# A transformer layer on eight cores: the first normalisation's scale and shift folded into the q, k and v weights and their biases

**Profiler page.** The page is one execution under the profiler, slowest core; times in us unless marked ns, Lnnn a source line. Parts: engine busy times, 40 slices in busy tenths (PEclk is TensorE's granted clock), DMA queues, the critical chain, the costliest instruction groups (busy, mean ns, idle before and its releaser), DMA issues.

```text
span 512.6 us, 6575 instructions; the slowest of 8 cores (503.6 to 512.6 us)
## 1 busy us (share of the span) xinstructions
PE 466.6 (91%) x2424; PEld 302.5 (59%) x2424; DVE 320.4 (63%) x534; ACT 227.8 (44%) x424; POOL 170.9 (33%) x143
## 2 busy tenths in 40 slices
PE   0689899999969699999999999999999977999997
PEld 0378687787757455544554445543343676888885
DVE  7459457878837587656776577644940749445333
ACT  1463424424310166555665476567775447232110
POOL 7210000001000067776676676778670100000000
PEclk9869899999998899999999999999999989999999
DMA  7928897945059411225044200008103960000002
GB/s 185 337 96 191 254 281 211 285 156 142 1 155 213 107 29 45 53 62 124 3 98 107 59 6 5 18 1 255 36 0 100 252 243 1 1 1 0 0 2 82
DMA packets 29016, 53.79 MB, mean 105 GB/s; under 512 B 2920, under 2 KB 2984, under 8 KB 28984
## 3 DMA queue, kind: packets, MB, share of 16 engines
q1 hardware_dynamic: 28984, 53.37, 37.9%
HBM read 41.72 MB, written 11.56 MB: 104 GB/s over the span
## 4 chain that ended last, share of the span: by engine, by line
PE 72%; DVE 12%; DMA 6%; ACT 3%; POOL 3%; issue 3%; SPq 0%; POOLq 0%; ACTq 0%; DVEq 0%
PE bank L597 13%; PE bank L555 11%; PE bank L672 10%; PE bank L663 10%; PE bank L814 9%; PE bank L800 7%; PE bank L682 5%; DVE mpart L1052 3%; POOL pair L341 3%; DMA k_dram<-st 2%; DMA qs<-mrow 2%; DMA ks<-k_dram 2%; PE bank L528 1%; ACT prob L932 1%; PE bank L629 1%
## 5 line engine op out<-in xcount | busy, mean ns | idle before, releaser
L1052 DVE TENSOR_REDUCE mpart<-bank 128x1 f32<-128x512 f32 x256 | 160.7, 682 | 72.7 <-PE bank L555 71.9
L341 POOL TENSOR_TENSOR pair<-prob 128x512 f32<-128x512 f32 x112 | 147.0, 1341 | 111.1 <-ACT prob L932 110.9
L932 ACT ACTIVATE prob<-bank 128x512 f32<-128x512 f32 x256 | 132.6, 616 | 83.9 <-PE bank L663 83.1
L555 PE MATMUL bank<-ks,qs 96*128 96x512 f32 x256 | 108.7, 433 | 9.9 <-DMA qs<-mrow 4.4
L663 PE MATMUL bank<-qs,ks 97*128 97x512 f32 x256 | 93.2, 413 | 1.0 <-ACT prob L932 0.6
L555 PEld LDWEIGHTS bank<-ks,qs 96*128 96x128 f32 x256 | 49.1, 193 | 55.0 <-issue 20.0
L672 PE MATMUL bank<-prob,vs 128*32 128x512 f32 x512 | 63.0, 598 | 0.7 <-ACT prob L932 0.5
L663 PEld LDWEIGHTS bank<-qs,ks 97*128 97x128 f32 x256 | 48.5, 192 | 23.0 <-ACT prob L932 12.1
L502 POOL TENSOR_TENSOR rstd<-var_eps,minus_half 128x1 f32<-128x1 f32 x20 | 11.5, 573 | 121.3 <-DVE var_eps L1011 121.3
L913 ACT ACTIVATE st<-bank,cols 128x512 fp32r<-128x512 f32 x20 | 13.8, 689 | 43.9 <-PE bank L597 36.9
L800 PE MATMUL bank<-h_hi,w_hi 128*128 128x512 f32 (+1 forms) x80 | 28.7, 359 | 4.0 <-DVE h_lo L1232 3.6
(11 more groups left out here) (131 smaller groups left out, 682.6 us busy)
## 6 DMA issues: line engine op xcount, KB each, us to landing
ks<-k_dram SPq DMA_DIRECT2D x48, 256.0 KB, 7.7
k_dram<-st SPq DMA_DIRECT2D x16, 512.0 KB, 7.0
w_raw<-in_fc_w SPq DMA_DIRECT2D x8, 1024.0 KB, 13.1
ada<-in_ada_w SPq DMA_DIRECT2D x6, 1024.0 KB, 11.9
x_in<-in_x SPq DMA_DIRECT2D x8, 512.0 KB, 8.8
qs<-q_dram SPq DMA_DIRECT2D x12, 256.0 KB, 7.6
q_dram<-st SPq DMA_DIRECT2D x4, 512.0 KB, 7.9
wk_raw<-in_qkv_w SPq DMA_DIRECT2D x2, 512.0 KB, 14.0
```

The costliest lines, as they stand in the source:

```text
L341: engine.tensor_tensor(pair[pair_slot(s, p)][:, j, :], prob[2 * p % RING][:, j, :], prob[(2 * p + 1) % RING][:, j, :], ALU.add).then_inc(p ...
L555: nc.tensor.matmul(mx_ps[n % NBANK][:, :], qs[s % 3][0:STACK, j, q * P:(q + 1) * P], ks[s % 2][0:STACK, j, c * CH:(c + 1) * CH], start=Tru ...
L932: nc.scalar.activation(prob[kt % RING][:, j, :], score_bank(HG * n + j)[:, :], ACT.Exp, scale=SCALE).then_inc(exp_done, 1)
L1052: nc.vector.tensor_reduce(mpart[:, jq, c:c + 1], mx_ps[n % NBANK][:, :], AX_X, ALU.max).then_inc(mx_free, 1)
```

**Starting point.**

| quantity | before |
|---|---|
| median of three executions | 516.33 us (515.85 to 519.38) |
| the profiled execution's own time | 514.38 us |
| its span, slowest core | 512.6 us (cores 503.6 to 512.6) |
| TensorE busy, over the span | 466.6 us (91%) |
| VectorE, ScalarE, GpSimd busy | 320.4, 227.8, 170.9 us |
| 9 to 20 us: TensorE busy, DMA share | 7.62 us, 0.96 |
| 20 to 29.5 us: TensorE busy, granted clock | 2.25 us, 0.58 |
| 36.5 to 55 us: TensorE busy, granted clock | 16.64 us, 1.00 |
| 55 to 88 us: TensorE busy | 33.00 us |

**Computes.**

```python
ssg = jax.nn.silu(c) @ ada_w + ada_b
msa_shift, msa_scale, msa_gate, mlp_shift, mlp_scale, mlp_gate = jnp.split(ssg, 6, axis=-1)
def modulate(h, shift, scale):
    return h * (1.0 + scale[:, None, :]) + shift[:, None, :]
h = modulate(_layernorm(x, ln1_w, ln1_b), msa_shift, msa_scale)
qkv = h @ qkv_w + qkv_b
q, k, v = jnp.split(qkv, 3, axis=-1)
...
attn = jax.nn.softmax(scores, axis=-1)
...
x = x + msa_gate[:, None, :] * a
h = modulate(_layernorm(x, ln2_w, ln2_b), mlp_shift, mlp_scale)
h = jax.nn.gelu(h @ fc1_w + fc1_b, approximate=True)
...
```

**Modification.** The scale mod_w is no longer applied to h but to the rows of wk, wq and wv, as they are rounded (upper part on ScalarE, lower part on VectorE in one operation). The shift mod_b goes through the raw weights into three bias vectors qkv_b: four products with a 32-column operand and four one-column products turn each into columns on TensorE (early_bias, early_columns). The turned tiles are rounded straight from PSUM, on ScalarE (hi) and VectorE (lo); h32 is gone. Piece 1 of ada (scale) is loaded and used ahead of piece 0, and piece 0 is loaded after wk and the next x. GpSimd's memset of the row of ones in ks0 is replaced by two small DMAs from the tile `ones`.

```diff
             load_x(0)
-            load_ada(0)
             load_ada(1)
             load_wk(0)
+            load_wk(1)
             load_x(1)
-            load_wk(1)
+            load_ada(0)
...
+            sp.wait_ge(consts_set, 2)
+            for n in range(2):
+                sp.dma_start(ks[0][STACK:STACK + 1, 2 * n:2 * n + 2, :].bitcast(F32).rearrange("o j (q p) -> o (j q) p", p=HD), ones[:, :]).then_inc(ones_set, 16)
...
-            nc.gpsimd.memset(ks[0][STACK:STACK + 1, :, :].bitcast(F32), 1.0).then_inc(ones_set, 1)
-            pool.wait_ge(ones_set, 1)
...
-                nc.gpsimd.tensor_tensor(w_lo[0][:, k:k + 2, :], w_raw[0][:, k:k + 2, :], w_hi[0][:, k:k + 2, :].bitcast(F32), ALU.subtract).then_inc(wk_lo_done, 1)
...
+            def row_parts(dst, vec, mat, sem_):
+                for k in range(KT):
+                    last = nc.tensor.matmul(dst[k * HD:(k + 1) * HD, :], vec[:, k, :], mat[:, k, :], start=True, stop=True)
+                last.then_inc(sem_, 1)
...
+            def early_bias(at, n):
+                pe.wait_ge(part_done, at)
+                pe.wait_ge(b_rep_done, 1)
+                if n >= 1:
+                    pe.wait_ge(w_loaded[n], 16)
+                row_parts(mx_ps[0], mod_b_rep, w_raw[n], part_full)
...
+            early_ada(0, 1)
+            pe.wait_ge(pick_done, KT)
+            early_columns(0)
...
+            pe.wait_ge(hT_done, 2)
+            for k in range(KT):
+                pe.wait_ge(wk_lo_done, k + 1)
+                for u in range(2):
+                    first_terms(u, 0, k)
+            early_ada(1, 0)
             transposes(2)
             transposes(3)
-            first_outputs(0, 0)
-            first_outputs(1, 0)
+            early_columns(1)
+            pe.wait_ge(hT_done, TT)
             for u in range(2):
-                first_outputs(u, 1)
+                for k in range(KT):
+                    last = first_terms(u, 1, k)
+                last.then_inc(out_full, 1)
+                if u == 0:
+                    early_bias(2, 0)
+            early_columns(2)
+            early_bias(3, 1)
...
+                if u == 2:
+                    early_columns(3)
+                if u == 3:
+                    early_bias(4, 2)
+                if u == 4:
+                    early_columns(4)
...
-                for j in range(KT):
-                    last = nc.scalar.activation(h32[n % 2][:, j, :], turn_bank(n)[:, j, :], ACT.Identity,
-                                                bias=mod_b[:, 0, j:j + 1], scale=mod_w[:, 0, j:j + 1])
-                last.then_inc(h32_done, 1)
+                nc.scalar.activation(hT_hi[c % 2][:, :, tok], turn_bank(n)[:, :, :], ACT.Copy).then_inc(hT_hi_done, 1)
...
+            def upper_k():
+                act.wait_ge(mod_done, 1)
+                for k in range(KT):
+                    act.wait_ge(wk_loaded[k // 2], 16)
+                    nc.scalar.activation(w_hi[0][:, k, :], w_raw[0][:, k, :], ACT.Identity, scale=mod_w[:, 0, k:k + 1]).then_inc(wk_hi_done, 1)
...
-                nc.vector.tensor_copy(hT_hi[c % 2][:, :, tok], h32[n % 2][:, :, :]).then_inc(hT_hi_done, 1)
                 dve.wait_ge(hT_hi_done, n + 1)
-                nc.vector.tensor_tensor(hT_lo[c % 2][:, :, tok], h32[n % 2][:, :, :], hT_hi[c % 2][:, :, tok].bitcast(F32),
+                nc.vector.tensor_tensor(hT_lo[c % 2][:, :, tok], turn_bank(n)[:, :, :], hT_hi[c % 2][:, :, tok].bitcast(F32),
                                         ALU.subtract).then_inc(hT_done, 1)
...
+            def lower_k(k):
+                dve.wait_ge(wk_hi_done, k + 1)
+                nc.vector.scalar_tensor_tensor(w_lo[0][:, k, :], w_raw[0][:, k, :], mod_w[:, 0, k:k + 1], w_hi[0][:, k, :].bitcast(F32),
+                                               ALU.mult, ALU.subtract).then_inc(wk_lo_done, 1)
...
             x_stats(0)
             x_stats(1)
             normalise(0)
             normalise(1)
-            modulation_column(0)
-            modulation_column(1)
+            lower_h(0)
+            lower_h(1)
+            modulation_column(0, 1)
+            modulation_scale(0)
+            dve.wait_ge(mod_done, 1)
+            lower_k(0)
+            lower_k(1)
             x_stats(2)
+            lower_k(2)
             x_stats(3)
+            lower_k(3)
...
```

More of the change, by code:

```diff
@@ L194, in build @@
         mod_w, mod_b = sb("mod_w", [P, 2, KT]), sb("mod_b", [P, 2, KT])
+        mod_b_rep, qkv_b = sb("mod_b_rep", [P, KT, HD]), sb("qkv_b", [P, 3 * KT])
         stats, mv = sb("stats", [P, TT, 6]), sb("mv", [P, TT, 2])
@@ L210, in build @@
         r |= overlay(nc, ctx, "stack_b", [("ks1", full, F32R)],
-                     [("wk_raw", W, F32), ("wk_hi", W, F32R), ("wq_raw", W, F32), ("wq_hi", W, F32R)],
-                     [("wk_lo", W, F32R), ("wk_hi_", W, F32R), ("wq_lo", W, F32R)],
+                     [("wk_lo", W, F32R), ("wk_hi", W, F32R), ("wq_raw", W, F32), ("wq_hi", W, F32R)],
+                     [("wk_sp2", [P, 2, KT, D], F32), ("wq_lo", W, F32R)],
                      [("wk_sp", [P, 2, KT, D], F32), ("ada2", W, F32), ("ada3", W, F32)],
@@ L218, in build @@
                       ("w1_raw0", W, F32), ("w1_hi0", W, F32R)],
[L219 to L220 removed]
+                     [("qs0_sp", W, F32), ("w1_lo0", W, F32R)], [("qs01_sp", [P, 2, KT, D], F32), ("wk_raw", W, F32)])
         r |= overlay(nc, ctx, "work",
@@ L224, in build @@
                      + [(f"x_in{n}", [P, 2, D], F32) for n in range(2)] + [(f"xn{n}", [P, D], F32) for n in range(2)]
-                     + [(f"h32_{n}", tile, F32) for n in range(2)] + [(f"st{n}", [P, 2, CH], F32R) for n in range(NST)]
+                     + [(f"st{n}", [P, 2, CH], F32R) for n in range(NST)]
                      + [("part", [P, 2, D], F32)],
@@ L238, in build @@
         hT_hi, hT_lo = [r["hT_hi0"], r["hT_hi1"]], [r["hT_lo0"], r["hT_lo1"]]
-        x_in, xn, h32 = [r["x_in0"], r["x_in1"]], [r["xn0"], r["xn1"]], [r["h32_0"], r["h32_1"]]
+        x_in, xn = [r["x_in0"], r["x_in1"]], [r["xn0"], r["xn1"]]
         st, part = [r[f"st{n}"] for n in range(NST)], r["part"]
@@ L280, in build @@
         mod_tmp, mod_done = sem("mod_tmp"), sem("mod_done")
-        wk_hi_done = [sem(f"wk_hi_done{n}") for n in range(2)]
-        wk_lo_done, w_hi_done, w_lo_done = (sem(n) for n in ("wk_lo_done", "w_hi_done", "w_lo_done"))
+        wk_hi_done, wk_lo_done, w_hi_done, w_lo_done = (sem(n) for n in ("wk_hi_done", "wk_lo_done", "w_hi_done", "w_lo_done"))
+        b_rep_done, qkv_b_done = sem("b_rep_done"), sem("qkv_b_done")
         stats_done, mv_done, eps_done, rstd_done = sem("stats_done"), sem("mv_done"), sem("eps_done"), sem("rstd_done")
-        xn_done, turned, h32_done, hT_hi_done, hT_done = sem("xn_done"), sem("turned"), sem("h32_done"), sem("hT_hi_done"), sem("hT_done")
+        xn_done, turned, hT_hi_done, hT_done = sem("xn_done"), sem("turned"), sem("hT_hi_done"), sem("hT_done")
         out_full, hi_done = sem("out_full"), sem("hi_done")
@@ L442, in _ @@
                 load_k(1, c)
-            sp.wait_ge(ones_set, 1)
+            sp.wait_ge(ones_set, 32)
             sp.dma_start(ks[1][STACK:STACK + 1, :, :].bitcast(F32), ks[0][STACK:STACK + 1, :, :].bitcast(F32)).then_inc(ones_copied, 16)
@@ L504, in _ @@
             pool.wait_ge(consts_set, 1)
[L505 to L508, removed]
-                nc.gpsimd.tensor_tensor(w_lo[0][:, k:k + 2, :], w_raw[0][:, k:k + 2, :], w_hi[0][:, k:k + 2, :].bitcast(F32), ALU.subtract).then_inc(wk_lo_done, 1)
-            for n in range(TT, NKT):
+            for n in range(NKT):
                 rstds(n, n % TT)
@@ L523, in _ @@
         def _(pe):
+            def row_parts(dst, vec, mat, sem_):
+                for k in range(KT):
+                    last = nc.tensor.matmul(dst[k * HD:(k + 1) * HD, :], vec[:, k, :], mat[:, k, :], start=True, stop=True)
+                last.then_inc(sem_, 1)
             def partials(dst, n, sem_):
                 pe.wait_ge(ada_loaded[n], 16)
-                for k in range(KT):
-                    last = nc.tensor.matmul(dst[k * HD:(k + 1) * HD, :], silu_rep[:, k, :], ada[n][:, k, :], start=True, stop=True)
-                last.then_inc(sem_, 1)
+                row_parts(dst, silu_rep, ada[n], sem_)
             def columns(dst, n, sem_):
@@ L539, in transposes @@
                 if n >= TT:
-                    pe.wait_ge(h32_done, n - 1)
+                    pe.wait_ge(hT_done, n - 1)
                 for j in range(KT):
@@ L554, in maximum @@
                     pe.wait_ge(mx_free, n - NBANK + 1)
+                elif n == 1:
+                    pe.wait_ge(qkv_b_done, 3)
                 nc.tensor.matmul(mx_ps[n % NBANK][:, :], qs[s % 3][0:STACK, j, q * P:(q + 1) * P],
@@ L608, in output, with early_ada, early_columns @@
                     maximum(*m)
+            def early_ada(at, n):
+                if at >= 1:
+                    pe.wait_ge(part_done, at)
+                partials(mx_ps[0], n, part_full)
```

(162 more changed lines are left out.)

10 lines of the change are left out of this document (removed).

**Outcome.** Faster: a run takes 0.75% less time than it did.

The kernel after takes 0.9925 of the time of the kernel before (95% interval 0.9901 to 0.9950), which is 3.9 us of 517.07 us, where 3 us were forecast. The medians of twelve executions each are 515.24 and 517.07 us; the ratio is not that of the medians, since executions in which one die ran at a lower clock are left out of it.

A forecast was written before the change was run, and what follows sets the result against it. TensorE was taken to nearly fill the time from the first products of k: 12.9 us gained before, 12.1 lost behind, 2 back from clock and VectorE; 3 off 516.3 gives 513.3 us, 8 in 10 between 509.5 and 517.5.

The forecast's parts named there:

- The statistics start 2.5 us earlier without the memset: Start, VectorE: den lasted 5.28 us beside GpSimd's 6.92 us memset; without it the statistics wait for x alone, 2.5 us off.
- One ada piece instead of two before the first product, 2.8 us off: Start: one ada piece and its columns fewer before the first product takes half of 3.57 and of 2.04 us off.
- Of the 9.7 us from the columns to the first product some 2 stay, 7.6 off: Start, columns' end to first product: only the scale, two columns operations and one quarter of wk stay; 7.6 us off.
- First product near 16.6 us: End of the serial start: the first product of k should start near 16.6 us, 12.9 us earlier.
- TensorE gets 12.1 us more behind it, a freer VectorE and an earlier clock give 2 back: Behind the first product: ada piece 0 2.8, turns 2.0, biases 5.3 plus about 1, waits about 1; 2 us back.
- The way to the other side: Biases go product, copy, columns, add in series; stores of k wait; two 3 us waits and q delayed give 520 us.

**Why the prediction was right.**

The forecast of 3 us off (513.3 us, from 516.33) came true with 3.9 us off 517.07, ratio 0.9925. The main cause of the measured gain is that GpSimd's memset of a row of ones no longer runs beside VectorE's operation den (one tensor_scalar on 128x4 elements), which in the kernel before lasted 5.27 us instead of 0.17 and held up the statistics of the first tiles behind it. With that memset put back in the kernel after, 0.6 of the 3.9 us were left (ratio 0.9988); with the memset alone taken out of the kernel before, 2.5 us were gained (0.9952); with the memset kept in the kernel after but moved to 10.8 us, behind den and the first two tiles, the gain stayed whole (0.9895). The rest of the change, the fold with its new load order, starts the products of k 8.2 us earlier (20.9 us instead of 29.1, with the memset put back) and gives nearly all of it back: without the bias products, their copies and their columns the kernel took 5.1 us less.

- **The statistics start 2.5 us earlier without the memset.** Right: 7.11 us instead of 9.42. The forecast did not say that its net rests on this term, but its sum has it so: 2.5 of its 3 us, 0.5 for all the rest; the runs gave 3.3 and 0.6.
- **One ada piece instead of two before the first product, 2.8 us off.** Mis-sized: from the start of the ada products to the end of the columns it was 5.61 us before and 3.66 us after, 1.95 off. With one piece, TensorE waits 0.8 us for the copy of the sums, which the second piece had covered. The new load order belongs to this step: with the loads of the kernel after put back in the old order, the first product of k came 2.7 us later.
- **Of the 9.7 us from the columns to the first product some 2 stay, 7.6 off.** Right: 2.14 us stay (15.63 to 17.77), 7.5 off. The forecast read all of the 9.7 us as scaling, splitting and turning tiles; about 3.8 of them were no work: mod_w took 1.78 instead of 0.16 us and one cast 2.57 instead of 0.42 while GpSimd subtracted wk_lo. With that subtraction moved to VectorE in the kernel before, besides the memset taken out, the kernel gained 5.8 us (ratio 0.9888) without any fold.
- **First product near 16.6 us.** 17.8 us on the profiled core, 17.7 in the median of the cores; the 1.2 us are the 0.85 us of the ada step and small shortfalls of the other two terms.
- **TensorE gets 12.1 us more behind it, a freer VectorE and an earlier clock give 2 back.** Too high by 3 us: the time from the first product of k to the first of v grew by 7.2 us (29.8 to 36.9). That is by the medians of the cores; on the two profiled cores, whose rows follow, it grew by 8.1 us (29.75 to 37.84). They show 3.8 us more for the shift's products, the turns of two tiles, the columns and a short wait (23.47 to 27.24), and 5.4 us for the biases (three times 1.0 and 0.79), less 1.6 us of low clock from 50 to 62 us and 0.5 us of waiting for the next normalised tile (1.86 to 1.32). The 1.0 us that is left lies in the products of k and q themselves: the first 48 of k took 0.5 us longer in their three groups (8.8 us instead of 8.3), and the others before that wait 0.4. The turns cost 1.1 us and not 2.0, and no bias product ran at the low clock. An earlier rise of the clock gave nothing in the first 48 products of k: 21.5 of them, as the median of the cores, ran at the low clock, and 21 before. Without the biases the kernel took 5.1 us less, so that this term reaches the end about in full.
- **The way to the other side**, waits in series for the biases that delay the stores, did not come: between the first product of k and the first of v TensorE waited for VectorE's lower part of two turned tiles (0.8 us) and for the next normalised tile (1.3 us), and for no bias.

The two mis-sized terms were opposite in sign: too much gained ahead of the first product (12.9 for 11.4 us), too much lost behind it (10.1 for 7.2 us). That is why the net came out near, and in so far it was luck.

Two pages of the Trainium skill bear on the cause. The Trainium skill, page "SBUF — State Buffer", section "Who interferes with whom", says that VectorE and GpSimd share one pair of ports under an exclusive lock, so that where both need it the second to start waits for the whole of the first. This case's traces agree: den ended with the memset (8.54 and 8.51 us), mod_w with wk_lo (21.80 and 21.78). The same section says that a VectorE instruction with two SBUF inputs meets a GpSimd instruction that reads SBUF, but not one that only writes it. The runs agree: mod_w was held by the subtraction (1.78 us), and not by the memset when that was moved to 10.8 us (0.16 us). The section "Mode 2×_2P — use both read ports for one tensor" of the Trainium skill's page "VectorE: DVE Perf Modes" places f32 tensor_scalar and copies from SBUF among those that take both ports; den and the cast are of these, and they were the two longest holds (5.27 and 2.57 us).

**What to carry to other kernels.**

Look in the timeline for a tiny VectorE operation that takes microseconds and ends when a GpSimd instruction ends; moving that GpSimd instruction in time, or to another engine, can be worth more than a rewrite of the algebra, and it adds no work. A fold that shortens a serial start has to be priced at the stage behind it: where TensorE is full, each product that the fold adds comes out at the end about one for one (here 5.4 us of bias work, 5.1 us of time). When a large change moves the time little, run its smallest part alone first; here the row of ones written by DMA instead of a memset, a few lines, gave 2.5 us alone, of 3.9 for the whole.

**What was not expected.**

- From 50 to 62 us the granted clock was 0.86 on six cores of the kernel before, after a wait of 1.86 us on the profiled core, and 1.00 on all of the kernel after. A wait of 1.32 us at the same place in the kernel after left it at 1.00, and so did one of 2.11 us in the kernel before with both pieces of work taken off GpSimd; so the length of the one wait alone does not tell whether the clock falls.
- The rows of the granted clock are not to be trusted in the start: from 9.9 to 12 us the kernel after shows 1.00, but eight turns took 2.02 us there and 1.09 us at 24.57, where the row shows 1.00 too. With the memset put back they show 1.00 from 21 to 24 us, where products of k took 0.41 us each, as long as at the low clock. The length of equal products tells the clock there.
- One memset on a single partition of 8192 elements takes GpSimd 6.92 us, longer than its two subtractions on 128x1024 elements together (2.34 and 2.39 us).
